# Dividing each visit's sums by their denominators inside layer 1, and a last stage that adds the heads in PSUM

**Profile.** The page is one execution under the profiler, slowest core; times in us unless marked ns, Lnnn a source line. Parts: engine busy times, 40 slices in busy tenths (PEclk is TensorE's granted clock), DMA queues, the critical chain, the costliest instruction groups (busy, mean ns, idle before and its releaser), DMA issues.

```text
span 2115.5 us, 28647 instructions
## 1 busy us (share of the span) xinstructions
PE 1892.1 (89%) x10817; PEld 558.6 (26%) x10817; DVE 1757.8 (83%) x1454; ACT 1406.2 (66%) x1502; POOL 1137.5 (54%) x1045
## 2 busy tenths in 40 slices
PE   5999999715699999999999999999999999999973
PEld 3333333611122222222222222222222222222233
DVE  4989888533589898988989898988989898898968
ACT  2988988213477777777777776777777676676720
POOL 0000000004477777767777776777777777777720
PEclk9999999556799999999999999999999999999998
DMA  7878772013121312122121212122121212211142
GB/s 228 280 258 284 253 259 84 1 35 79 55 71 52 75 48 73 48 73 60 59 75 48 73 48 73 49 69 67 56 74 48 73 48 74 58 63 53 48 134 55
DMA packets 176620, 193.69 MB, mean 92 GB/s; under 512 B 20482, under 2 KB 137218, under 8 KB 176130
## 3 DMA queue, kind: packets, MB, share of 16 engines
q1 hardware_dynamic: 152032, 165.90, 25.5%
q10 hardware_dynamic: 24450, 25.96, 3.6%
HBM read 164.68 MB, written 27.13 MB: 91 GB/s over the span
## 4 chain that ended last, share of the span: by engine, by line
PE 69%; SPq 4%; DVE 3%; issue 1%; ACT 1%; DMA 1%; DVEq 0%
PE l_ps L1445 49%; PE l_ps L1421 15%; PE l_ps L1431 4%; SPq L1168 2%; SPq L1171 1%; DVE o L1546 1%; DVE y L1585 1%; ACT acc_sb L1288 1%; SPq L1186 0%; DMA sums_in<-acc_t 0%; PE fin_ps L1536 0%; ACT l_ps L1311 0%; SPq L1178 0%; DMA acc_t<-acc_sb 0%; DVE t_tile L1376 0%
## 5 line engine op out<-in xcount | busy, mean ns | idle before, releaser
L1376 DVE COPY_PREDICATED t_tile<-code_tile,l_ps 128x1024 f32<-128x1024 int8 x1024 | 1339.3, 1311 | 232.7 <-PE l_ps L1431 91.0
L1231 POOL TENSOR_SCALAR t_tile<-r_rows_sb,tau_f 128x1024 f32<-128x1024 f32 x1024 | 1131.2, 1117 | 476.2 <-PE l_ps L1445 406.7
L1311 ACT ACTIVATE l_ps<-l_ps 128x1024 f32<-128x1024 f32 x1024 | 1031.9, 1008 | 484.9 <-PE l_ps L1421 482.2
L1445 PE MATMUL l_ps<-t_tile,xw_pair 128*64 128x512 f32 x4096 | 1132.9, 632 | 29.3 <-ACT acc_sb L1288 27.8
L1421 PE MATMUL l_ps<-i_table,j_table 12*128 12x512 bf16 x2048 | 403.0, 391 | 74.7 <-DVE t_tile L1376 45.2
L1431 PE MATMUL l_ps<-i_table,j_table 6*128 6x512 bf16 x2048 | 403.1, 390 | 3.3 <-ACT l_ps L1311 3.2
L1421 PEld LDWEIGHTS l_ps<-i_table,j_table 12*128 12x128 bf16 x2048 | 96.4, 91 | 928.9 <-DVE t_tile L1376 484.6
L1445 PEld LDWEIGHTS l_ps<-t_tile,xw_pair 128*64 128x64 f32 x4096 | 206.1, 136 | 268.2 <-issue 234.3
L724 POOL MEMSET x_one<- 128x32 f32 x1 | 0.2, 151 | 368.4 <-POOLq L443 368.4
L526 ACT ACTIVATE code_t<-tp 128x2048 int8<-128x2048 bf16 x64 | 120.2, 1878 | 37.4 <-PE tp L589 34.7
L495 DVE SCALAR_TENSOR_TENSOR t<-code_t,dense 128x1024 f32<-128x1024 int8 x96 | 114.5, 1220 | 31.8 <-ACT code_t L526 31.5
(11 more groups left out here) (160 smaller groups left out, 476.7 us busy)
## 6 DMA issues: line engine op xcount, KB each, us to landing
raw<-in_adj SPq DMA_DIRECT2D x32, 2048.0 KB, 9.2
code_tile<-codes_t SPq DMA_DIRECT2D x512, 128.0 KB, 2.3
codes_t<-code_t ACTq DMA_DIRECT2D x64, 256.0 KB, 4.3
r_rows_sb<-r_rows SPq DMA_DIRECT2D x32, 512.0 KB, 10.3
acc_t<-acc_sb ACTq DMA_DIRECT2D x16, 512.0 KB, 2.6
sums_in<-acc_t SPq DMA_DIRECT2D x16, 512.0 KB, 5.8
xT_sb<-in_xT SPq DMA_DIRECT2D x1, 1024.0 KB, 15.7
out_nodes<-o SPq DMA_DIRECT2D x2, 512.0 KB, 3.8
```

What stands on the lines that cost most here:

```text
L1231: nc.gpsimd.tensor_scalar(t_tile[:, n % T_TILES, e, :], r0_rows[:, v % 2, e, :], NEVER, g.tau_f[:, jt, h:h + 1], ALU.min, ALU.max).then_in ...
L1311: nc.scalar.activation(half, half, ACT.Relu, scale=-1.0).then_inc(rectified, 1)
L1376: nc.vector.copy_predicated(t_tile[:, n % T_TILES, e, :], code_tile[:, n % CODE_TILES, :], slot[s % SLOTS1].rearrange("p c k -> p (c k)")) ...
L1445: last = nc.tensor.matmul(acc[e * F:(e + 1) * F, c, :], xw_pair[:, q % 2, jt, e, :], t_tile[:, n % T_TILES, e, c * BANK:(c + 1) * BANK], s ...
```

**Timings so far.**

| | us |
|---|---|
| time, median of 3 runs (lowest to highest) | 2118.38 (2115.31 to 2121.39) |
| the profiled execution: its own time | 2117.26 |
| the profiled execution: its span | 2115.5 |
| busy in it: PE / DVE / ACT / POOL | 1892.1 / 1757.8 / 1406.2 / 1137.5 |
| last matmul of layer 1 ends | 2031.8 |
| first load of the last stage is issued | 2035.8 |
| first matmul of the last stage | 2042.7 |
| last head sum of the last stage ends | 2102.9 |

**Task.**

```python
# layer 1: 8 heads, 8 kinds of edges, edges < 0 absent
e = S1[rows[:, None], kidx] + S2[rows[None, :], kidx]
e = where(valid, leaky_relu(e, 0.2), 0.0)
attn = softmax(e, axis=1)
out = einsum('ijh,jhd->ihd', attn, Vh).reshape(n, h * d)
out = out @ Pw + Pb
x = layernorm(x + out)            # eps 1e-5, over 64 features
```

**Modification.** In each visit `v` of layer 1 the sums of visit `v - 1` are now divided. The two denominator rows go to DRAM, come back spread over 128 partitions (128x16), are inverted by VectorE, go to DRAM again and come back as rows broadcast over 64 partitions each; GpSimd multiplies `acc_sb` by them, and SyncE's queue stores the divided sums. These steps are issued at tiles 3, 6, 12, 15 and 22 of the visit, the inversion at tile 9 and the product at tile 19. The last visit's sums stay on the chip and are divided in the last stage. There `vp_fold` becomes the weights (128x64), the sums stream past it in rows of 512, the four pairs of heads are added in PSUM, ScalarE copies the result, and TensorE transposes it back. The norm goes in four parts of 8 tiles instead of two of 16. The general program gets its own division, which is not run here.

```diff
+SETTLE_AT = (3, 6, 12, 15, 22)
+INVERT_AT = 9
+SCALE_AT = 19
 TABLE_LOADS = 48
+
+
+LAST = QUADS * NBM - 1
...
-        g.vp_fold = sb("vp_fold", [P, H // 2, 2 * F + 2], F32)
+        g.vp_fold = sb("vp_fold", [P, H // 2, F], F32)
...
+        g.last_sums = g.x1_one[:, 0:IBM]
         g.rows_stored, g.pieces_stored = sem("r0_stored"), sem("pieces_stored")
         g.sums_stored = sem("sums_stored")
-        g.sums_out = [sem(f"sums_out{n}") for n in range(2)]
+        g.sums_out = [sem(f"sums_out{b}") for b in range(NBM)]
...
+                def settle(v, stage):
+
+                    if stage == 0:
+                        sp.wait_ge(acc_read, v + 1)
+                        sp.dma_start(g.den_dram[v], acc_sb[F - 1:P:F, v % 2, :]).then_inc(den_stored, 16)
+                    elif stage == 1:
+                        sp.wait_ge(den_stored, 16 * (v + 1))
+                        rows = g.den_dram[v].rearrange("e (p k) -> (e p) k", k=2 * IBM // P)
+                        sp.dma_start(den_sp[:, v % 2, :], rows).then_inc(den_spread, 16)
+                    elif stage == 2:
+                        sp.wait_ge(inverted, v + 1)
+                        rows = g.rec_dram[v].rearrange("e (p k) -> (e p) k", k=2 * IBM // P)
+                        sp.dma_start(rows, den_sp[:, v % 2, :]).then_inc(rec_stored, 16)
+                    elif stage == 3:
+                        sp.wait_ge(rec_stored, 16 * (v + 1))
+                        if v >= 1:
+                            sp.wait_ge(scaled, v)
+                        for e in range(2):
+                            sp.dma_start(rec_bc[e * F:(e + 1) * F, :],
+                                         g.rec_dram[v, e:e + 1, :].to_broadcast([F, IBM])).then_inc(rec_in, 16)
+                    else:
+                        sp.wait_ge(scaled, v + 1)
+                        sp.dma_start(sums_at(v), acc_sb[:, v % 2, :]).then_inc(g.sums_out[visits[v][1]], 16)
...
+                    if v >= 1 and jt in SETTLE_AT:
+                        settle(v - 1, SETTLE_AT.index(jt))
                     load_codes(n)
...
+                    if v >= 1 and jt == SCALE_AT and e == 1:
+                        pool.wait_ge(rec_in, 32 * v)
+                        sums = acc_sb[:, (v - 1) % 2, :]
+                        nc.gpsimd.tensor_tensor(sums, sums, rec_bc[:], ALU.mult).then_inc(scaled, 1)
...
-                        act.wait_ge(g.sums_out[v % 2], 16 * (v // 2))
-                    nc.scalar.activation(acc_sb[:, v % 2, :], acc.rearrange("p c k -> p (c k)"),
-                                         ACT.Copy).then_inc(acc_read, 1)
-
-                def store_sums(v):
-                    q, b = visits[v]
-                    act.wait_ge(acc_read, v + 1)
-                    dst = g.acc_dram[b // 2 * GROUPS + q // 2, :, q % 2, b % 2 * IBM:(b % 2 + 1) * IBM]
-                    act.dma_start(dst, acc_sb[:, v % 2, :]).then_inc(g.sums_out[v % 2], 16)
...
+                    if v >= 1 and jt == INVERT_AT and e == 0:
+                        dve.wait_ge(den_spread, 16 * v)
+                        nc.vector.reciprocal(den_sp[:, (v - 1) % 2, :], den_sp[:, (v - 1) % 2, :]).then_inc(inverted, 1)
...
+            for n in range(LOADS):
+                b, i = divmod(n * BANK, IB1)
+                if n * BANK % IBM == 0:
+                    sp.wait_ge(g.sums_out[n * BANK // IBM], 16 * (QUADS - (n * BANK // IBM == NBM - 1)))
+                if n >= IN:
+                    sp.wait_ge(projected, (n - IN) // 2 + 1)
+                for group in range(GROUPS):
+                    pairs = PAIRS - (group == GROUPS - 1 and n * BANK // IBM == NBM - 1)
+                    src = g.acc_dram[b * GROUPS + group, :, 0:pairs, i:i + BANK]
+                    sp.dma_start(sums[:, n % IN, group * PAIRS:group * PAIRS + pairs, :],
+                                 src).then_inc(sums_loaded[n % IN], 16)
+            for m in range(PAIRED):
...
-            for c in range(CHUNKS):
-                n, slot = c // PER_LOAD, c % SLOTS
-                pe.wait_ge(sums_loaded[n % IN], 16 * GROUPS * (n // IN + 1))
-                if c >= SLOTS:
-                    pe.wait_ge(divided, c - SLOTS + 1)
-                for t in range(ITC):
-                    i = (c % PER_LOAD * ITC + t) * P
-                    for q in range(HP):
-                        last = nc.tensor.matmul(ps[:, slot, t * HP + q, 0:2 * F + 2], sums[:, n % IN, q, i:i + P],
-                                                g.vp_fold[:, q, :], start=True, stop=True)
+            def project(m):
+
+                for h in range(2):
+                    n = 2 * m + h
+                    pe.wait_ge(sums_loaded[n % IN], 16 * GROUPS * (n // IN + 1))
+                if m >= 2:
+                    pe.wait_ge(p_copied, m - 1)
+                for q in range(HP):
+                    kept = m == PAIRED - 1 and q == HP - 1
+                    if kept:
+                        pe.wait_ge(scaled, 1)
+                    for h in range(2):
+                        rows = last_sums[:, h * BANK:(h + 1) * BANK] if kept else sums[:, (2 * m + h) % IN, q, :]
+                        last = nc.tensor.matmul(p_ps[h * F:(h + 1) * F, m % 2, :], g.vp_fold[:, q, :], rows,
+                                                start=(q == 0), stop=(q == HP - 1))
                 last.then_inc(projected, 1)
+
+            def turn(m):
+                pe.wait_ge(p_copied, m + 1)
+                for t in range(TB):
+                    last = nc.tensor.transpose(o_ps[:, m, t, :, :].rearrange("p h c -> p (h c)"),
+                                               p_sb[:, m % 2, t * P:(t + 1) * P], g.ident[:])
+                last.then_inc(turned, 1)
+
+            pe.wait_ge(den_set, 2)
+            for c in range(2):
+                last = nc.tensor.matmul(den_ps[:, c, :], den_at[:].rearrange("p e c -> p (e c)"),
+                                        last_sums[:, c * BANK:(c + 1) * BANK], start=True, stop=True)
+            last.then_inc(den_made, 1)
+            project(0)
+            for m in range(1, PAIRED):
+                project(m)
+                turn(m - 1)
+            turn(PAIRED - 1)
...
-            def add_heads(c):
-                dve.wait_ge(divided, c + 1)
-                nc.vector.tensor_reduce(o[:, c * ITC:(c + 1) * ITC, :],
-                                        y[:, c % SLOTS, :, :, :].rearrange("p t h c -> p t c h"), AX.X,
-                                        ALU.add).then_inc(y_read, 1)
+            for e in range(2):
+                at = (e + 1) * F - 1
+                nc.vector.tensor_copy(den_at[:, e, :], g.ident[:, at:at + 1].to_broadcast([P, F])).then_inc(den_set, 1)
+            dve.wait_ge(den_made, 1)
+            nc.vector.reciprocal(rec_bc[:], den_ps[:].rearrange("p c k -> p (c k)")).then_inc(inverted, 1)
+            dve.wait_ge(inverted, 1)
+            nc.vector.tensor_tensor(last_sums, last_sums, rec_bc[:], ALU.mult).then_inc(scaled, 1)
 
             def center(m):
 
                 part, shape = o[:, tiles(m), :], [P, NTN, F]
-                dve.wait_ge(y_read, (m + 1) * CHUNKS // NORMS)
-                step(nc.vector.tensor_tensor(part, part, g.x1[:, tiles(m), :], ALU.add))
+                dve.wait_ge(turned, m + 1)
+                by_half = "p (h t) c -> p h t c"
+                step(nc.vector.tensor_tensor(part.rearrange(by_half, h=2),
+                                             o_ps[:, m, :, :, :].rearrange("p t h c -> p h t c"),
+                                             g.x1[:, tiles(m), :].rearrange(by_half, h=2), ALU.add))
...
-            norm = (center, variance, scale)
-            for c in range(CHUNKS):
-                n = c % SLOTS
-                dve.wait_ge(projected, c + 1)
-                nc.vector.reciprocal(rden[:, n, :, :], ps[:, n, :, 2 * F:2 * F + 2]).then_inc(rden_step, 1)
-                if c >= 1:
-                    add_heads(c - 1)
-                heads = ps[:, n, :, 0:2 * F].rearrange("p m (s c) -> p m s c", s=2)
-                shape = [P, ITC * HP, 2, F]
-                dve.wait_ge(rden_step, c + 1)
-                if c >= SLOTS:
-                    dve.wait_ge(y_read, c - SLOTS + 1)
-                nc.vector.tensor_tensor(y[:, n, :, :, :].rearrange("p t (q s) c -> p (t q) s c", s=2), heads,
-                                        rden[:, n, :, :].unsqueeze(3).to_broadcast(shape),
-                                        ALU.mult).then_inc(divided, 1)
-
-                m, stage = divmod(c - CHUNKS // NORMS, CHUNKS // NORMS)
-                if m == 0 and stage < len(norm):
-                    norm[stage](0)
-            add_heads(CHUNKS - 1)
-            for stage in norm:
-                stage(NORMS - 1)
+            for m in range(PAIRED):
+                center(m)
+                variance(m)
+                scale(m)
 
         @block.scalar
         def _(act):
-            for m in range(NORMS):
+            def copy_out(m):
```

(105 more changed lines are left out.)

**Estimate beforehand.** VectorE was taken to bound layer 1 and the old last stage, the loads the new one. From 2118.4 us, 36 us saved in the last stage and 5 us added for reciprocals gave 2087 us, range 2075 to 2102.

**Outcome.**

| | before | after |
|---|---|---|
| time, median (lowest to highest) | 2119.26 us (2115.31 to 2121.39) | 2084.53 us (2083.24 to 2085.74) |
| span of the profiled execution | 2115.5 us | 2081.4 us |
| last matmul of layer 1 ends | 2031.8 | 2030.25 |
| from there to the end of the span | 83.7 us | 51.15 us |

What follows compares the result with a forecast made beforehand.

Steps and rivals of the forecast that it cites:

- In layer 1 VectorE sets the rate: Layer 1: thirteen predicated copies back to back, 1.40 us a step; fifteen reciprocals at 0.35 us paid in full, 5 us.
- GpSimd's product fits into its lead: Layer 1: product of 2.25 us, its delay paid back within four tiles from 0.61 us rest a tile; counted as nothing.
- The rival, that the broadcasts land in 10 us: Layer 1: reciprocal broadcasts take 10.3 us, GpSimd stalls VectorE 45 us in all, 2132 us; slower by over 0.3%: 0.03.
- VectorE paces the last stage before: Old last stage: VectorE's sixteen chunks set the pace, last head sum ending at 2102.9, then 12.6 us of normalisation and store.
- The loads bound the stage after and end at 2061: New last stage: loads of 8.4 MB at some 310 GB/s take 27 us, from about 2034 to 2061.
- 2 us for the rest of the part before: New last stage, behind the last projection: finishing the previous part, its square waiting on ScalarE behind the last copy, 2 us.
- 1 us was set aside for a lower clock: New last stage: of the 37 us saved, 1 us taken off for a lower clock.
- The large reciprocal of the last visit: New last stage: some 6 us by the small reciprocal's per-element cost, running under the loads.

**Why the prediction came close, and which of its steps failed.**

The main cause of the measured 34.7 us is that VectorE no longer divides and adds the heads in the last stage. It did so in sixteen chunks, at 3.09 us each where the norm of the first half did not come between, and nothing else in that stage was as slow. With three quarters of that work left out of the old kernel, and nothing else changed, the time fell by 26.3 us (2117.95 to 2091.63) and a chunk to 1.79 us, TensorE's own pace; the stage from layer 1's last matmul to the end fell by 24.6 us, from 83.7 to 59.1. The change takes the division into layer 1 and the sum into PSUM, and the same stage falls from 83.7 to 51.15 us. The 8 us of the stage beyond the 24.6 were not isolated by a run. The traces place 4.5 us of them at the very end: from the start of the last norm to the end of the span it took 12.6 us before and 8.1 after, as that norm and its store cover 8 tiles instead of 16. The loads also start 2.65 us earlier behind layer 1's last matmul, but the first matmul on them does not (10.9 us before, 10.8 after).

Point by point:

- "In layer 1 VectorE sets the rate", so 5 us for fifteen reciprocals. This step failed. With the division alone added to the old kernel the time was the same (ratio 0.9992, 0.9981 to 1.0004). The row that seemed to show thirteen copies back to back lasts 18.24 us, and thirteen copies of 1.31 us are 17.0: gaps too small for the view to split the row are inside it. Where the view does split it, VectorE waits 0.16 us for TensorE in each tile of 2.82 us. TensorE's matmuls run without a gap beside it, and between 1400 and 1500 us of the kernel before, the chain that ended last goes through them for 98% of its time and not once through VectorE. That VectorE did not set the pace is shown by the run; that TensorE did is read from the trace, as no run made its work shorter. A reciprocal of 0.24 us fitted the gap left to it, and the next copies started on time.
- GpSimd's product fits into its lead and costs nothing. Right: it took 2.37 us, forecast 2.25, and was made up within three tiles. The rival, that the broadcasts land in 10 us, did not occur: the thirty of 256 KB landed in 3.4 to 5.2 us, 3.9 in the median.
- VectorE paces the last stage before. Right, by the 26.3 us that three quarters of its work were worth.
- The loads bound the stage after and end at 2061. The end was about right (the rate falls to nothing after 2060), by another way. They moved 7.9 MB, not 8.4, since the last visit's sums stay on the chip, and ran at some 360 to 400 GB/s, not 310 (the kernel before had 403 in one of its slices too). But they stopped for some 4 us until one of the four slots for loaded sums was free, 1.8 of them because the first projection ran 5.42 us instead of 3.65. With six slots instead of four they did not stop, and the stage was 4.9 us shorter.
- Behind the last projection 2 us for the rest of the part before (the stage goes in four parts, 0 to 3, each with loads, a projection, a copy, transposes and a norm). This term was too small: the last norm began 4.7 us after its transposes. Three norms of 5.05 us were in a row, not two, because ScalarE's square of part 1 stands behind the copy of part 2, and TensorE's transposes of part 1 behind the projection of part 2. With TensorE's transposes put first the span ended 2.4 us sooner after the third projection, and with ScalarE's square put ahead of its copy as well 3.9 us sooner.
- 1 us was set aside for a lower clock. It was more: the first projection took 1.8 us longer than at the full clock and the third 2.7.
- The large reciprocal of the last visit, "some 6 us by the per-element cost of the small one". The number was right (6.56 us), but the small one's 0.25 us for 16 elements make 16 us for 1024, so it does not follow from there. Under the loads either would have been hidden: the product is wanted at 2065.7 and was ready at 2041.8.
- So the stage gave 32.5 us, not 36, and layer 1 took nothing, not 5: two errors of similar size and opposite sign in a sum that came out 2.5 us from the time. The mechanism of the last stage before was foreseen; that the number came so close is luck.

How the rest of the stage's 8 us divides between the longer rows of 512, the sum in PSUM and the norm in quarters instead of halves stays open; it wasn't tried.

**What to carry to other kernels.**

Before work is charged to an engine in a pipelined loop, see whether its gap is zero or merely small, and whether the period of the loop is its own work or another engine's: a gap of 0.16 us in 2.82 was enough for a reciprocal of 0.24 us, spread over all partitions, as consecutive rows on VectorE overlap by 0.11 us. When a stage is freed of its slowest engine, look next at what stands in order on each of the others: a copy that waits for a load, put ahead of work that is ready, holds that work up as well: with the transposes put first, a square whose input was ready at 2060.6 started at 2065.0, behind the copy of the next part. A change of a few us at the end of a kernel whose time varies by ten between runs is read from the stage in the trace, not from the medians. One trace of each kernel does not settle the last microsecond or two either: in the four traces with the new last stage, the first projection started 10.2 to 12.7 us after layer 1's last matmul at the same code.

**What the runs showed of the hardware.**

A reciprocal of 128x1024 from PSUM took 6.56 us on VectorE where a product of the same size took 1.22 and a reciprocal of 128x16 took 0.25: for 1024 elements a partition, 6.4 ns an element against 1.2. The Trainium skill, on its page VectorE: DVE Perf Modes (First, the fixed hardware budget), says that the reciprocal is an iterative divide with a repeat count of 8; the trace does not show the repeats; here the large one took 5.4 times as long as a product. The last visit's lay under the loads and cost nothing. In layer 1, where VectorE has 0.16 us to spare in a tile, fifteen of them would by estimate not have been hidden (none was tried there): spreading the denominators over 128 partitions made each 0.24 us.

TensorE stood idle for 7 us before its first projection of the last stage, and then sixteen records took 5.42 us (5.4 to 6.5 in the four traces that have this stage), against 3.65 at the full clock; the records of part 2, after a wait of 5.65 us, took 6.32. The granted clock was 0.50 from 2041 to 2044.5, which is the lower level of 1.2 GHz, and 0.99 from there to 2050; it was 0.50 again from 2056 to 2060 and 1.00, which is 2.4 GHz, from 2062.6. The Trainium skill, TensorE: Matmul & The Clock Gate (HAM oscillation — how this bites in real kernels), describes a kernel that starts each tile cold after a wait for a DMA, and the traces agree, with 0.50 at the start of both projections that follow a wait. Here the low clock reaches further than TensorE, for the loads of part 2 wait for the slots of part 0 and so started 1.8 us later than they would have at the full clock. How much of the time that cost was not isolated.

Small falls of that clock also come at the starts of visits in layer 1, where TensorE waits some 2 us for the read of `acc`. After one such wait in the kernel after, four records took 1.53 us and the next four 1.98, against 1.08:

```profile
620.75 1.53 PE L1504 MATMUL l_ps<-t_tile,xw_pair 128*64 128x512 f32 x4 [2.11 <-ACT acc_sb L1348]
...
622.76 1.98 PE L1504 MATMUL l_ps<-t_tile,xw_pair 128*64 128x512 f32 x4
...
625.00 1.08 PE L1504 MATMUL l_ps<-t_tile,xw_pair 128*64 128x512 f32 x4
```

The granted clock was 0.66 from 620 to 625 and 1.00 in the five microseconds behind. That visit took 93.9 us against 92.3 in the kernel before, where the same matmuls ran at 1.08 after a wait of 1.97. Over four traces the length of this visit goes with its granted clock: 92.3 us at 1.00 (the kernel before), 93.9 at 0.98 (after), 95.1 at 0.96 (before with the division alone) and 96.7 at 0.95 (after with both orders changed). The last eight visits took the same within 0.1 us in the kernels before and after, with the division and without.
